# The product with C of every fourth group of states moved from VectorE to GpSimd, in a selective scan

## The diff under test

In the slots with g = 3 VectorE scans from PSUM into state in SBUF and goes on to its next work; GpSimd multiplies state with C in place, at the start of that slot's work, ahead of the input for three slots on. TensorE waits for a new semaphore there. ScalarE's wait for a free decay buffer is for the scan alone where the group two back is such a one, and for VectorE's product otherwise.

```diff
@@ batches
                 for slot in range(SLOTS):
+                    if "weigh" in tasks and itself:
+                        tasks["weigh"](now, slot // G, slot % G)
                     ahead = slot + AHEAD[name_of]
@@
+        def weighed_by(b, j, g):
+
+            if g < 0:
+                j, g = j - 1, g + G
+            return (b * DC + j) * (G - 1) + (g + 1)
+
@@ SyncE, ahead of the loads of B and C
-                wait(sp, weighed, (b - 1) * (DC * G))
+                wait(sp, weighed, (b - 1) * (DC * (G - 1)))
+                sp.sem_inc(pace, 1)
+                wait(sp, pool_weighed, (b - 1) * DC)
                 sp.sem_inc(pace, 1)
@@ GpSimd
+            def weigh(t, j, g):
+
+                if g != G - 1:
+                    return
+                b, parity = t
+                pool.wait_ge(scanned, b * (DC * G) + (j * G + g + 1))
+                pool.sem_inc(pace, 1)
+                X.tensor_tensor(state[:, g, :], state[:, g, :],
+                                C_all[:, parity, g * GN:(g + 1) * GN, :].rearrange("p n l -> p (n l)"), ALU.mult)\
+                    .then_inc(pool_weighed, 1)
@@ ScalarE
-                wait(act, weighed, q - 1)
+                if (g + 2) % G < G - 1:
+                    wait(act, weighed, weighed_by(b, j, g - 2))
+                else:
+                    wait(act, scanned, q - 1)
@@ VectorE
+                if g == G - 1:
+                    V.tensor_tensor_scan(state[:, g, :], hidden, state[:, g, :], 0.0, ALU.mult, ALU.add)\
+                        .then_inc(scanned, 1)
+                    return
                 V.tensor_tensor_scan(hidden, hidden, state[:, g, :], 0.0, ALU.mult, ALU.add).then_inc(scanned, 1)
@@ TensorE
-                pe.wait_ge(weighed, q + 1)
+                if g == G - 1:
+                    pe.wait_ge(pool_weighed, b * DC + (j + 1))
+                else:
+                    pe.wait_ge(weighed, weighed_by(b, j, g))
```

More of the change, by code:

```diff
@@ L866, in selective_scan @@
         scanned, weighed, summed = sem("scanned"), sem("weighed"), sem("summed")
+        pool_weighed = sem("pool_weighed")
         y_skip, y_ready = sem("y_skip"), sem("y_ready")
@@ L1049, in _ @@
             batches("pool", pool, main, {
-                "norm": norm, "ssm": ssm_norm, "dt": make_dt, "y": gate_y, "out": out})
+                "norm": norm, "ssm": ssm_norm, "dt": make_dt, "y": gate_y, "out": out, "weigh": weigh})
         @block.scalar
```

## The program it belongs to

```python
xc = silu(conv(x) + conv_b)                 # (b, D, L), a causal convolution of 4 taps
dt = softplus(dt_r @ dt_proj_w.T + dt_bias)
def step(h, inp):
    x_t, dt_t, B_t, C_t = inp
    dA = exp(dt_t[..., None] * A)
    dBx = dt_t[..., None] * B_t[:, None, :] * x_t[..., None]
    h = dA * h + dBx
    y = einsum('bdn,bn->bd', h, C_t)
    return (h, y)
y = (ys + D_param[None, :, None] * xc) * silu(z)
return y @ out_proj_w.T
```

## Baseline

| | |
|---|---|
| time, median of 3 runs | 2123.16 us (2120.45 to 2125.48) |
| profiled execution | 2120.03 us, span 2118.2 us |
| TensorE busy | 1674.5 us (79% of the span) |
| VectorE busy | 1709.9 us (81%) |
| ScalarE busy | 904.0 us (43%) |
| GpSimd busy | 907.0 us (43%) |
| GpSimd's inputs (line 1007) | 256 of 2366 ns |
| VectorE's scans (line 1163) | 256 of 2291 ns |
| VectorE's products with C (line 1165) | 256 of 1224 ns |

### Its profile

One profiled execution on the slowest core, in us unless ns is written; L12 is line 12 of the kernel. 1 busy time (PEld: TensorE's weight loads), 2 busy tenths in 40 slices (PEclk: granted clock), 3 DMA queues, 4 the chain that ended last, 5 costly groups with the idle time before them and its releaser, 6 DMA issues. The chain is left out here.

```text
span 2118.2 us, 21290 instructions
## 1 busy us (share of the span) xinstructions
PE 1674.5 (79%) x5906; PEld 1084.2 (51%) x5906; DVE 1709.9 (81%) x2501; ACT 904.0 (43%) x1914; POOL 907.0 (43%) x670
## 2 busy tenths in 40 slices
PE   7999889988963767787788878788777777767587
PEld 3444444444431655565556556556556556544543
DVE  4878877877763289999999998999998999997555
ACT  3233332332321355554554654645645645653211
POOL 1112111111111165764764765765755755774111
PEclk9999998998976788998998898999999999999899
DMA  7000010000002110200200200200200200200301
GB/s 280 10 26 15 15 31 16 15 30 11 10 15 57 58 49 1 100 1 10 100 1 11 101 1 11 100 1 10 102 1 11 100 1 10 91 20 1 121 21 60
DMA packets 40013, 86.01 MB, mean 41 GB/s; under 512 B 8336, under 2 KB 9616, under 8 KB 39888
## 3 DMA queue, kind: packets, MB, share of 16 engines
q1 hardware_dynamic: 39888, 84.60, 11.3%
HBM read 71.75 MB, written 12.85 MB: 40 GB/s over the span
## 5 line engine op out<-in xcount | busy, mean ns | idle before, releaser
L1277 PE MATMUL c_y<-c_state,c_ident 128*128 128x256 f32 x2048 | 555.7, 419 | 264.6 <-DVE c_state L1165 264.6
L1007 POOL TENSOR_TENSOR c_state<-c_dtx,c_B_all 128x1024 f32<-128x1024 f32 x256 | 602.3, 2366 | 116.5 <-PE c_y L1277 111.5
L1071 ACT ACTIVATE c_decay<-c_dt,c_A_neg 128x256 f32<-128x256 f32 x1024 | 427.8, 465 | 453.2 <-DVE c_state L1165 449.7
L1163 DVE TENSOR_TENSOR_SCAN c_decay<-c_decay,c_state 128x1024 f32<-128x1024 f32 x256 | 586.5, 2291 | 42.2 <-DMA c_C_all<-bc_rows 12.4
L1277 PEld LDWEIGHTS c_y<-c_state,c_ident 128*128 128x128 f32 x2048 | 407.0, 207 | 398.5 <-DVE c_state L1165 311.1
L1165 DVE TENSOR_TENSOR c_state<-c_decay,c_C_all 128x1024 f32<-128x1024 f32 x256 | 313.4, 1224 | 8.8
L1306 PE MATMUL c_front<-c_xnT,c_in_proj 128*128 128x256 f32 x944 | 235.2, 397 | 1.0 <-ACT c_xnT L1082 0.9
L1306 PEld LDWEIGHTS c_front<-c_xnT,c_in_proj 128*128 128x128 f32 x944 | 181.4, 197 | 44.0 <-issue 16.4
L300 POOL TENSOR_TENSOR a_rstd<-a_var_eps,a_minus_half 128x3 f32<-128x3 f32 x21 | 17.9, 853 | 415.0 <-DVEq L502 415.0
L675 PE MATMUL a_down_bank<-a_w_down,a_actT 128*128 128x512 f32 x352 | 180.9, 667 | 2.3 <-ACT a_actT L590 2.3
L1196 DVE SCALAR_TENSOR_TENSOR c_xc<-c_padded,c_conv_w,c_xc 128x256 f32<-128x256 f32 x192 | 138.0, 719 | 22.5 <-ACT c_padded L1098 16.7
(11 more groups left out here) (239 smaller groups left out, 1914.2 us busy)
## 6 DMA issues: line engine op xcount, KB each, us to landing
c_B_all<-bc_rows SPq DMA_DIRECT2D x32, 512.0 KB, 8.4
c_C_all<-bc_rows SPq DMA_DIRECT2D x32, 512.0 KB, 9.0
a_x_in<-x SPq DMA_DIRECT2D x16, 256.0 KB, 2.7
c_in_proj<-in_proj SPq DMA_DIRECT2D x2, 2048.0 KB, 15.8
a_x_res<-x SPq DMA_DIRECT2D x16, 256.0 KB, 2.6
x_after_router<-a_x_out SPq DMA_DIRECT2D x16, 256.0 KB, 2.1
c_x_in<-x_after_router SPq DMA_DIRECT2D x8, 512.0 KB, 10.5
c_x_res<-x_after_router SPq DMA_DIRECT2D x8, 512.0 KB, 11.0
```

The source lines that it names most:

```text
L1007: X.tensor_tensor(state[:, g, :].rearrange("p (n l) -> p n l", n=GN), a, B_all[:, parity, g * GN:(g + 1) * GN, :], ALU.mult).then_inc(inpu ...
L1071: last = A.activation(decay[g % 2][:, n, :], dt[:, j % 2, :], ACT.Exp, scale=A_neg[:, j, g * GN + n:g * GN + n + 1])
L1163: V.tensor_tensor_scan(hidden, hidden, state[:, g, :], 0.0, ALU.mult, ALU.add).then_inc(scanned, 1)
L1277: last = T_.matmul(y_bank[j % 2][:, 0:L], ident[:], state[:, g, n * L:(n + 1) * L], start=(g == 0 and n == 0), stop=(g == G - 1 and n == G ...
```

## Expected

The prediction took VectorE to bound the scan stage (929 of 1000 us busy). It summed 73 us saved, less 29 of waits and 12 of stretched operations, to 32 us off 2123: 2091 us, range 2062 to 2122.

## Measured

Change in run time: +6.5%.

The changed kernel takes 2260.57 us (median of 4 runs, 2259.19 to 2261.60) against 2123.35 us (the median of 4 runs of the kernel before; the table above has three of them): a ratio of 1.0647, 95% interval 1.0628 to 1.0665. It is 137 us slower, outside the range forecast and on the other side.

What follows compares the result with a forecast made beforehand.

Steps and rivals of the forecast that it cites:

- That VectorE bounds the stage: Scan stage: VectorE sets the pace, 929 of 1000 us busy, against 790 for TensorE and 635 for GpSimd.
- The products taken from VectorE, 73 us: VectorE, scan stage: 64 of 256 products leave it, 1.14 us each, 73 us in all, the most to gain.
- The product would start 3.2 us behind its scan: GpSimd, fourth group: dt, waiting for ScalarE's soft, stands ahead, so the product runs from 3.2 to 5.5 us after the scan.
- The sum 1.9 us behind the product: TensorE, fourth group: it has summed the product 1.9 us after GpSimd ends it, at about 7.5 us behind the scan.
- That VectorE would wait 0.6 to 1 us for the late sum in about half the blocks, 29 us in all: VectorE, skip of y and next group's input: waits where no convolution or norm intervenes, 32 times 0.9, 29 us given back.
- the prediction's own sum: Whole kernel: 73 gained, less 29 for waits and 12 for stretched VectorE operations, 32 us off 2123.
- Longer VectorE instructions beside a busier GpSimd, 12 us: VectorE's operations on SBUF alone, such as the convolution, stretch while GpSimd is busy; 12 us more allowed.
- The way to the other side: Late product delays TensorE's sums and GpSimd's inputs; every eighth of a batch waits 1.5 us, about 2150 us; slower 0.12.
- the 7.5 forecast: TensorE, fourth group: the sum is done about 7.5 us after the scan, the product having ended at 5.5.
- A chance of 0.12 for slower: Whole kernel: slower by over 0.2% given 0.12, against 0.81 for faster by over 0.2% and 0.07 within 0.2%.

## Looking back

### Why the prediction was wrong

**The main cause.** The product that moved to GpSimd stands in that engine's order behind the dt task (which completes the softplus), and that waits for ScalarE; so it started 3.5 us after its scan had ended and then took 2.36 us of its own. TensorE, which sums in order, stood idle 294 us for it, was done with its sum 9.3 us behind the scan, and all its later work came late. With dt moved one slot back, behind the product, and nothing else changed, the kernel took 2096.9 us instead of 2260.6. The same move without the product on GpSimd gave 2077.3 us. So the product costs 6.5% in the one order and 1.05% in the other. The late place does its harm together with the product's length: with the product cut to a quarter of its columns in the same place (which leaves out the products of three of the four states) the kernel took 2128.4 us, 0.45% above the kernel before. That run also lightens GpSimd, whose added work by itself, as a product that nobody reads, cost 35 us.

**That VectorE bounds the stage: right for the kernel before.** It was busy 929 of 1000 us. After the change it is busy 794 of 1000, no engine is near full, and it is latency between the engines that sets the pace.

**The products taken from VectorE, 73 us: right in size.** Its scans and products went from 899.9 us busy (586.5 + 313.4) to 820.8 (439.7 + 235.1 + 146.0), 79 us less. All that VectorE does in the stage fell by only 47 us (1113 to 1066), since other instructions of it grew. The scan into SBUF took 2.28 us, as in PSUM, and the product 2.36 us on GpSimd.

**The product would start 3.2 us behind its scan: right.** It was 3.5 us in the mean of 64 blocks.

**The sum 1.9 us behind the product: wrong.** It was 3.4 us in the mean of 64 blocks. TensorE had idled 4.6 us in the mean, and the clock granted afterwards was at or near its lower level, 1.2 GHz: a sum (four matmuls, eight instructions in the profile) took 3.56 us after an idle time of 4.17 us, at a granted clock of 0.55, and in a kernel whose waits were filled another took 1.99 us after one of 0.71, at 1.00. Of the 64 sums of fourth groups 54 took over 3 us, where 4 did before. The kernel's mean granted clock fell from 0.905 to 0.880. Eight matmuls of zeros ahead of the wait brought it to 0.930 and the time to 2207.3 us, 53 us less, with the product as late as ever. In "TensorE: Matmul & The Clock Gate", under "What's actually happening", the Trainium skill has it that "the default state is throttled, and activity releases the throttle"; the trace agrees, with 3.56 against 1.99 us for the same work. Slow sums stood in the trace of before as well (2.60 us at 1304.01 after an idle time of 3.30 us; 3.78 us at 1310.85, where the granted clock was still 0.50 although TensorE had by then worked with short pauses since the first); I took the usual 1.9 us for a sum that by my own account came after a long wait.

**That VectorE would wait 0.6 to 1 us for the late sum in about half the blocks, 29 us in all: the step that failed most.** These are the blocks in which VectorE has no convolution or norm between the fourth group and its skip of y, the step that reads the sum. The prediction followed the late sum to its own two users and left out the rest of TensorE's order. The skip's waits were 46 us. But behind the sum stand also the projections, the convolution's source and the out-projection: VectorE's statistics of the output waited 57 us where they had waited 11, the convolution 52 us for its input (padded), which ScalarE copies from TensorE's late projection, and the copy of the projection that gives dt, B and C (ssm) 39 us where it had been 17. VectorE's idle time in the stage rose by 187 us. With the sum put behind the other work of its slot on TensorE the kernel took 2212.5 us, 48 us less. The delays also feed each other: GpSimd's inputs, which go into buffers that the sums free, waited 175 us for TensorE against 112 before. Put into the prediction's own sum, the stage has 79 us saved, 32 us of it lost again in VectorE's busy time and 187 us in its waits: 140 us slower.

**Longer VectorE instructions beside a busier GpSimd, 12 us: too small.** A product of the same size that nobody reads, added to the kernel before, cost 35 us (2154.9 against 2119.6), 23 of them busy time of the convolution. In the changed kernel the convolution grew from 138.0 to 161.5 us busy and the normalisation of x from 10.4 to 21.5. That GpSimd holds the convolution up can be read step by step: the 132 of its 192 steps that no GpSimd instruction overlaps took 484 ns in the mean and none over 486, the 60 others 1627 ns in the mean and up to 2620. In "SBUF — State Buffer", under "Who interferes with whom", the Trainium skill says that a VectorE instruction with two inputs in SBUF contends with a GpSimd instruction that reads SBUF, and one with at most one SBUF input, outside the performance modes that use both ports, does not. The trace agrees for the convolution, which has both inputs in SBUF and stretches from 719 to 841 ns in the mean, and for the scan, which has one input in PSUM and stays at 2.28 to 2.29 us. The normalisation, whose one large input is in SBUF, stretched all the same; whether it ran in such a mode no run shows.

**The way to the other side was named, and priced too low.** It had the late sums reach every block at 1.5 us, 108 us against 73, for about 2150 us (by its own terms 2123 + 35 = 2158). VectorE's waits grew by 187 us and not by 96, about 2.9 us for each of the 64 blocks. The path from scan to sum was 9.3 us long, 1.8 us over the 7.5 forecast (0.3 from the later start, 1.5 from the slow sum), and in six kernels with paths from 5.7 to 10.1 us the time rose with each longer path, from 2096.9 to 2288.7 us. A chance of 0.12 for slower was far too small for a kernel in which four engines wait for each other in a fixed order.

**What eats the gain even in the better order.** With dt behind the product on both sides, the kernel with VectorE's own products took 2077.3 us and the one with GpSimd's 2096.9. Over the stage VectorE's busy time fell by only 31 us (1082.4 to 1051.2), since the convolution took 141.7 us instead of 113.3 and three small instructions (the normalisation of x, its variance, the residual's addition) 24 us more, and its idle time rose by 48 us (76.6 to 124.8). TensorE still waited 139 us for the product: 2.35 us on GpSimd stand on the path from scan to sum where VectorE needs 1.2. How these two parts share the remaining 1% was not measured apart.

### What to carry to other kernels

Before work moves to a less busy engine, read the place that it gets in that engine's order and what the instruction ahead of it waits for; then follow the delay through everything that stands behind the first waiter in its own order, not only to the users of the result. A pause in front of TensorE can cost twice: here one of about 4 us was followed by a sum of 3.6 us at or near half the clock instead of 1.99. And test the order by itself: moving one task by one slot was worth more (42 us) than the change was forecast to give (32 us).

### What was not expected of the hardware

Matmuls of zeros by zeros, added to a kernel that was waiting, made it 53 us faster (2260.6 to 2207.3 us) by keeping TensorE's granted clock at 0.96 of full in the stage instead of 0.88; twice as many made it 28 us slower (2288.7), although the clock was 0.99, since they took some 7.1 us and the sum started 2.4 us behind the product that it waits for, where it had started at once. Moving dt one slot later on GpSimd, with no change in its work, took 25 us of busy time off VectorE's convolution (138.0 to 113.3 us): the 37 steps that a GpSimd instruction overlaps took 1036 ns in the mean, where the 41 such steps of before took 1586. How long an instruction of one engine takes hangs here on when another engine's run.
